# First mixer's projection: the values' projection in the keys' banks, three convolutions in a row, both norms after them, and the values' halves added per chunk

## The edit

The values are projected into `near` as soon as all keys are convolved, and the queries stay in `far`. VectorE starts with the keys' convolution; the rates' raw values are copied out of PSUM by ScalarE, and VectorE works on them after the keys. The three convolutions follow each other, then come the two reciprocals and norms. Sums of squares, rates and norms go to `far`, one bank or pair of banks each. Keys are turned in banks 0 and 1 of `near`, values in banks 2 and 3 (before: all four of `far`). The queries' norm is scattered in two parts with four sets of keys turned between them. GpSimd's addition of the values' two halves over all chunks at the end of the stage becomes one addition per chunk in the scan, into a tile of one chunk's size.

```diff
--- before.py
+++ after.py
@@ -268,7 +268,6 @@
         self.rows = [sb(f"rows{j}", [P, NCK, B, 2, CK]) for j in range(3)]
         self.project = sb("project", [D, 3, H, HD])
         self.k_toks, self.v_toks = (sb(n, [P, NCK, 2, P]) for n in ("k_toks", "v_toks"))
-        self.v_own = sb("v_own", [P, NCK, 2, OWN])
 
         self.token_rate, self.state_rate = sb("token_rate", [P, NCK, 2, H]), sb("state_rate", [P, 4, 2, NCK])
         self.w_in, self.w_out = sb("w_in", [P, B, STATE]), sb("w_out", [P, B, STATE])
@@ -370,7 +369,7 @@
         soft, rates = sb("soft", [P, 3, 2, L]), sb("rates", [P, 2, L])
         rate_wide = sb("rate_wide", [P, NCK, 8, CK])
         near, far = (local.enter_context(nc.psum_tensor(f"l0p_{n}", [P, BANKS, CH], F32)) for n in ("near", "far"))
-        bank_of = {K: near, Q: far, V: far}
+        bank_of = {K: near, Q: far, V: near}
 
         tap_ready = core.sem("l0p_tap_ready")
         rates_made, rates_read, rate_in, rate_soft = (core.sem(f"l0p_{n}") for n in ("rates_made", "rates_read", "rate_in", "rate_soft"))
@@ -405,8 +404,6 @@
                 fast.clear_halves(V, 2)
                 fast.clear_halves(Q, 3)
                 fast.draw_scan(order)
-                pool.wait_ge(v_kept, SETS)
-                nc.gpsimd.tensor_tensor(fast.v_own[:, :, :, :], fast.v_toks[:, :, :, 0:OWN], fast.v_toks[:, :, :, OWN:P], ALU.add)
 
             @block.tensor
             def _(pe):
@@ -423,21 +420,29 @@
 
                 def sum_squares(i):
                     pe.wait_ge(squared, i + 1)
+                    if i:
+                        pe.wait_ge(rooted, i)
                     for b in range(B):
-                        last = nc.tensor.matmul(near[:, 0, 0:L], fast.norm_sel[:, (7 - b) * H:(7 - b) * H + P], square[i][:, b, :],
+                        last = nc.tensor.matmul(far[:, 0, 0:L], fast.norm_sel[:, (7 - b) * H:(7 - b) * H + P], square[i][:, b, :],
                                                 start=b == 0, stop=b == B - 1)
                     last.then_inc(summed, 1)
 
-                def scatter_norms(i):
+                def scatter_norms(i, part):
 
                     pe.wait_ge(inverted, i + 1)
-                    for b in range(B):
-                        if b == 4:
-                            pe.wait_ge(normed, 2 * i + 1)
-                        last = nc.tensor.matmul(near[:, b // 2 % 2, b % 2 * L:(b % 2 + 1) * L], fast.norm_back[:, b, :], norm[:, i, :],
+                    if i or part:
+                        pe.wait_ge(normed, 2 * i + part)
+                    for b in range(4 * part, 4 * part + 4):
+                        last = nc.tensor.matmul(far[:, 2 + b // 2 % 2, b % 2 * L:(b % 2 + 1) * L], fast.norm_back[:, b, :], norm[:, i, :],
                                                 start=True, stop=True)
                         if b % 2:
                             last.then_inc(scattered, 1)
+
+                def turn_keys(sets):
+                    for s in sets:
+                        if s >= 2:
+                            pe.wait_ge(k_kept, s - 1)
+                        turn_set(K, near[:, s % 2, :], s).then_inc(k_turned, 1)
 
                 pe.wait_ge(weights_laid, 1)
                 project(K)
@@ -451,37 +456,36 @@
                 last.then_inc(rates_made, 1)
                 pe.wait_ge(rates_read, 1)
                 project(Q)
+                pe.wait_ge(convolved[K], BANKS)
+                project(V)
                 pe.wait_ge(norms_drawn, 1)
+                pe.wait_ge(convolved[Q], BANKS)
                 sum_squares(0)
                 pe.wait_ge(rates_drawn, 1)
                 pe.wait_ge(rates_ready, 1)
                 for at in range(4):
-                    nc.tensor.matmul(near[:, 3, at * 32:(at + 1) * 32], fast.state_sel[:, at, :],
+                    nc.tensor.matmul(far[:, 1, at * 32:(at + 1) * 32], fast.state_sel[:, at, :],
                                      rates[:, :, :].rearrange("p r (c l) -> p r c l", l=CK)[:, :, :, 0], start=True, stop=True)
                 pe.wait_ge(widened, 1)
                 for c in range(NCK):
-                    last = nc.tensor.matmul(near[:, 3, P + c * H:P + (c + 1) * H], rate_wide[:, c, :, :].rearrange("p s l -> p (s l)"),
+                    last = nc.tensor.matmul(far[:, 1, P + c * H:P + (c + 1) * H], rate_wide[:, c, :, :].rearrange("p s l -> p (s l)"),
                                             fast.token_sel[:, :, :, 0].rearrange("p g h -> p (g h)"), start=True, stop=True)
                 last.then_inc(rates_moved, 1)
-                scatter_norms(0)
-                pe.wait_ge(convolved[Q], BANKS)
-                project(V)
-                pe.wait_ge(normed, 2)
+                sum_squares(1)
+                scatter_norms(0, 0)
+                scatter_norms(0, 1)
+                scatter_norms(1, 0)
                 pe.wait_ge(fast.cleared, 2)
-                pe.wait_ge(rates_kept, 2)
-                for s in range(SETS):
-                    if s >= 2:
-                        pe.wait_ge(k_kept, s - 1)
-                    turn_set(K, near[:, 2 + s % 2, :], s).then_inc(k_turned, 1)
-                sum_squares(1)
-                scatter_norms(1)
+                pe.wait_ge(convolved[V], BANKS)
+                turn_keys(range(4))
+                scatter_norms(1, 1)
+                turn_keys(range(4, SETS))
                 pe.wait_ge(fast.cleared, 4)
-                pe.wait_ge(convolved[V], BANKS)
                 for s in range(SETS):
                     pe.wait_ge(v_ready, 2 * (s // 4 + 1))
-                    if s >= 4:
-                        pe.wait_ge(v_kept, s - 3)
-                    turn_set(V, far[:, s % 4, :], s).then_inc(v_turned, 1)
+                    if s >= 2:
+                        pe.wait_ge(v_kept, s - 1)
+                    turn_set(V, near[:, 2 + s % 2, :], s).then_inc(v_turned, 1)
 
             @block.scalar
             def _(act):
@@ -502,7 +506,13 @@
 
                 def root(i):
                     act.wait_ge(summed, i + 1)
-                    nc.scalar.sqrt(norm[:, i, :], near[:, 0, 0:L]).then_inc(rooted, 1)
+                    nc.scalar.sqrt(norm[:, i, :], far[:, 0, 0:L]).then_inc(rooted, 1)
+
+                def bend_values(g):
+                    act.wait_ge(convolved[V], 2 * (g + 1))
+                    for half in range(2):
+                        own = conv[V][64 * half:64 * half + 64, 2 * g:2 * g + 2, :, :].rearrange("p n t (c l) -> p (n t) c l", l=CK)
+                        nc.scalar.activation(fast.half(V, half, slice(4 * g, 4 * g + 4)), own, ACT.Silu).then_inc(v_ready, 1)
 
                 act.wait_ge(fast.weights_in, 16)
                 for j in (K, Q, V):
@@ -510,30 +520,29 @@
                 last.then_inc(weights_laid, 1)
                 act.wait_ge(tap_ready, 1)
                 tap(K)
+                act.wait_ge(rates_made, 1)
+                nc.scalar.copy(soft[:, 0].rearrange("p r l -> p (r l)"), far[:, 0, :]).then_inc(rates_read, 1)
+                tap(Q)
                 act.wait_ge(rate_in, 1)
                 nc.scalar.activation(soft[:, 1], soft[:, 1], ACT.Exp).then_inc(rate_soft, 1)
                 act.wait_ge(rate_soft, 1)
                 nc.scalar.activation(soft[:, 1], soft[:, 1], ACT.Ln, bias=1.0).then_inc(rate_soft, 1)
-                tap(Q)
+                tap(V)
                 silu(0, K)
+                silu(1, Q)
                 root(0)
                 act.wait_ge(rates_moved, 1)
-                nc.scalar.copy(fast.state_rate[:, :, :, :].rearrange("p a r c -> p (a r c)"), near[:, 3, 0:P]).then_inc(rates_kept, 1)
-                nc.scalar.copy(fast.token_rate[:, :, 0, :], near[:, 3, P:P + NCK * H].rearrange("p (c h) -> p c h", h=H)).then_inc(rates_kept, 1)
-                tap(V)
-                silu(1, Q)
+                nc.scalar.copy(fast.state_rate[:, :, :, :].rearrange("p a r c -> p (a r c)"), far[:, 1, 0:P]).then_inc(rates_kept, 1)
+                nc.scalar.copy(fast.token_rate[:, :, 0, :], far[:, 1, P:P + NCK * H].rearrange("p (c h) -> p c h", h=H)).then_inc(rates_kept, 1)
+                root(1)
+                bend_values(0)
+                bend_values(1)
                 for s in range(SETS):
                     act.wait_ge(k_turned, s + 1)
-                    nc.scalar.copy(four_chunks(fast.k_toks, s), near[:, 2 + s % 2, :].rearrange("p (c f) -> p c f", f=P)).then_inc(k_kept, 1)
-                root(1)
-                for g in range(2):
-                    act.wait_ge(convolved[V], 2 * (g + 1))
-                    for half in range(2):
-                        own = conv[V][64 * half:64 * half + 64, 2 * g:2 * g + 2, :, :].rearrange("p n t (c l) -> p (n t) c l", l=CK)
-                        nc.scalar.activation(fast.half(V, half, slice(4 * g, 4 * g + 4)), own, ACT.Silu).then_inc(v_ready, 1)
+                    nc.scalar.copy(four_chunks(fast.k_toks, s), near[:, s % 2, :].rearrange("p (c f) -> p c f", f=P)).then_inc(k_kept, 1)
```

(18 more changed lines are left out.)

## What the kernel has to compute

```python
q = l2norm(silu(short_conv(x @ Wq.T, cq)))   # short_conv: 4 taps along the tokens, plus its input
k = l2norm(silu(short_conv(x @ Wk.T, ck)))
v = silu(short_conv(x @ Wv.T, cv))           # the values have no norm
lr = softplus(x @ Wlr.T + BASE_LR)           # two rates for each token and head
_, o = lax.scan(step, (W_in0, W_out0), (q, k, v, lr) in 16 chunks of 16 tokens)
```

## The kernel as it stood

| | before |
|---|---|
| time, median of 3 runs | 993.18 us (992.81 to 997.11) |
| profiled execution: time | 993.18 us |
| profiled execution: span of the trace | 991.5 us |
| busy share over the span | PE 68%, DVE 64%, POOL 37%, ACT 34% |
| projection stage (`l0_project`) in the trace | 29.6 to 105.1 us |
| VectorE convolves keys / queries / values | 36.9-45.9 / 46.4-55.4 / 69.6-78.6 us |
| first tap of the keys out of ScalarE | 31.3 us |
| sum of squares, keys / queries (TensorE) | 49.9-55.8 / 82.8-86.4 us |
| rates moved by TensorE (L459, L463) | 1.0 and 3.7 us |
| VectorE multiplies the norm into keys / queries | 61.1-69.3 / 90.8-97.6 us |
| keys turned and copied (two banks) | 71.2-83.6 us, copies of 0.59 us |
| values turned and copied (four banks) | 95.5-100.1 us |
| a table load on ScalarE | 1.28 us |

### One profiled run, no edit

One profiled execution on the slowest core, in us unless ns is written; L12 is line 12 of the kernel. 1 busy time (PEld: TensorE's weight loads), 2 busy tenths in 40 slices (PEclk: granted clock), 3 DMA queues, 4 the chain that ended last, 5 costly groups with the idle time before them and its releaser, 6 DMA issues. The chain is left out here.

```text
span 991.5 us, 18972 instructions
## 1 busy us (share of the span) xinstructions
PE 671.7 (68%) x6876; PEld 514.3 (52%) x6876; DVE 631.2 (64%) x1684; ACT 340.4 (34%) x768; POOL 366.2 (37%) x483
## 2 busy tenths in 40 slices
PE   1487688888773455689999988064597742686674
PEld 1165566666551444577777768042475531355453
DVE  3674266666658767387777763567546647795795
ACT  1527111111112034466667643121134421551331
POOL 1540333333333045445645407354616650030231
PEclk9877555566755878699999999556889985887996
DMA  2000000000000040012000206173375523000000
GB/s 51 1 1 1 1 3 2 3 2 3 3 2 12 2 73 0 6 55 59 11 11 8 69 2 190 52 142 85 94 194 156 149 85 92 0 1 0 6 21 16
DMA packets 66286, 41.23 MB, mean 42 GB/s; under 512 B 11888, under 2 KB 64192, under 8 KB 66208
## 3 DMA queue, kind: packets, MB, share of 16 engines
q1 hardware_dynamic: 62432, 32.43, 13.6%
q0 software_dynamic: 3776, 7.78, 2.2%
HBM read 26.72 MB, written 13.47 MB: 41 GB/s over the span
## 5 line engine op out<-in xcount | busy, mean ns | idle before, releaser
L1656 ACT ACTIVATE l1a_weights<-l1a_score,l1a_low_top 128x128 f32<-128x128 f32 (+1 forms) x256 | 90.4, 425 | 37.7 <-DVE l1a_low_top L1688 35.9
L1688 DVE TENSOR_REDUCE l1a_low_top<-l1a_score 128x2 f32<-128x512 f32 (+1 forms) x96 | 66.1, 689 | 52.4 <-PE l1a_score L1565 51.6
L1520 POOL TENSOR_TENSOR l1a_q_of<-l1a_q_rows,l_quad_of 128x1024 fp32r<-128x1024 f32 x32 | 59.9, 1893 | 37.3 <-ACT l1a_q_rows L1645 37.3
L1711 DVE COPY l1a_weightsT<-l1a_flip 128x512 f32<-128x512 f32 x96 | 65.4, 682 | 0.6 <-PE l1a_flip L1600 0.5
L1562 PE MATMUL l1a_score<-l1a_k_rows,l1a_q_of 128*128 128x128 f32 (+1 forms) x256 | 52.4, 309 | 18.2 <-ACT l1a_weights L1656 11.0
L1200 POOL DMA_INDIRECT l_done<-l2e_done,l2r_rows x47 | 45.1, 959 | 43.7 <-DVE l2e_done L2403 43.1
L1600 PE MATMUL l1a_flip<-eye,l1a_weights 128*128 128x128 f32 x384 | 58.4, 275 | 0.1
L1562 PEld LDWEIGHTS l1a_score<-l1a_k_rows,l1a_q_of 128*128 128x128 f32 x256 | 37.7, 198 | 32.9 <-ACT l1a_weights L1656 20.9
L1600 PEld LDWEIGHTS l1a_flip<-eye,l1a_weights 128*128 128x128 f32 x384 | 46.6, 143 | 3.0 <-issue 0.6
L794 POOL TENSOR_TENSOR l0s_shared<-l0s_own,l0s_grown 128x512 f32<-128x512 f32 x16 | 17.1, 1072 | 82.7 <-ACT l0s_grown L784 82.7
L1183 POOL DMA_INDIRECT l_rows<-l2r_sent,l2r_slot x32 | 30.9, 966 | 29.0 <-DVE l2r_slot L1167 16.3
(11 more groups left out here) (525 smaller groups left out, 1944.1 us busy)
## 6 DMA issues: line engine op xcount, KB each, us to landing
l2e_wgu<-in_l_wgu SPq DMA_DIRECT2D x47, 128.0 KB, 2.1
l1e_w<-in_l_w SPq DMA_DIRECT2D x46, 128.0 KB, 2.3
l_rows<-l2r_rows SPq DMA_DIRECT2D x1, 3055.0 KB, 17.3
l2e_wd<-in_l_wd SPq DMA_DIRECT2D x47, 64.0 KB, 2.0
l2r_rows<-l_rows SPq DMA_DIRECT2D x3, 780.0 KB, 7.4
l2e_mixed<-l_done SPq DMA_DIRECT2D x8, 256.0 KB, 5.0
l_rows<-l1r_rows SPq DMA_DIRECT2D x1, 1483.5 KB, 11.1
l1r_rows<-l_rows SPq DMA_DIRECT2D x3, 387.0 KB, 4.2
```

The source lines that it names most:

```text
L1520: nc.gpsimd.tensor_tensor(q_of[i][:, 4 * g:4 * g + 4, :], rep(q_rows[:, g, :], 1, 4), rep(lat.quad_of[:, 0, 0:4], 2, L), ALU.mult).then_in ...
L1656: last = nc.scalar.activation(weights[s % 2][:, n * width:(n + 1) * width], score[s % 2][:, n * width:(n + 1) * width], ACT.Exp, bias=low_ ...
L1688: nc.vector.tensor_reduce(low_top[:, s % 2, 0:len(heads)], score[s % 2][:, :].rearrange("p (h k) -> p h k", k=key_tiles * P), AX.X, ALU.ma ...
L1711: nc.vector.tensor_copy(weightsT[s % 4][:, :], flip[s % 2][:, :]).then_inc(moved, 1)
```

## Measured

New time over old: 0.9848, so faster.

The changed kernel takes 979.14 us (median of 11 runs, 972.72 to 982.78) against 993.47 us for the kernel before, timed beside it (median of 12, 989.61 to 997.11). The ratio is 0.9848, with a 95% interval of 0.9826 to 0.9869, so the gain is 13 to 17 us. The profiled execution has a span of 976.3 us against 991.5.

A forecast was written before the change was run, and what follows sets the result against it. The projection stage was taken as bound by a relay of VectorE, TensorE and ScalarE, and at its end by GpSimd. 993.2 - 9.5 (stage) - 2.5 (clock) + 0.3 (additions) = 981.5 us, range 976 to 987.5.

The forecast's parts named there:

- The predicted stage: Projection stage, 29.6 to 105.1 us before the change: claimed to end some 9.5 us earlier, at about 95.5.
- The keys' convolution: VectorE in the projection stage: claimed to start once the first tap is out, at about 31.4 instead of 36.92 us.
- the rate work between the convolutions: VectorE in the projection stage: about 3 us, besides three convolutions of 8.95 us each.
- the keys' squares: ScalarE in the projection stage: claimed only at about 53 us, after table loads and the values' taps.
- the second sum of squares: TensorE in the projection stage: 3.6 us, after 5.85 for the first sum and 4.7 for the rates.
- the scattering: First norm on TensorE: claimed to follow the first sum, rates and second sum, at about 67 us.
- both norms with the four keys' sets between them: Late projection stage: norms and four sets of turned keys claimed to last from about 67 until about 88 us.
- the sets left after them: Stage's end: four keys' and eight values' sets, paced by ScalarE's copies at about 0.75 us each, until about 95.5.
- The reading that the three convolutions in a row close VectorE's waits: Projection stage: convolutions end near 61 instead of 78.6 us, and the 8.27 us idle before the second reciprocal goes.
- Clock of the scan's opening: Scan's opening products, 7.0 us at clock 0.50: may keep the higher clock without the idle; at best 3.4 us, counted 2.5.
- Additions in the scan: Sixteen additions of about 0.45 us on GpSimd: claimed to fit into its 36.8 us of idle time, costing 0.3 us.
- The slower end that the forecast warned of: Additions lengthen the scan's loop by 8 us, low-clock TensorE and ScalarE eat the stage's gain: about 998 us; slower, chance 0.03.

## Review

### Why the forecast was right, and which of its steps were not

**The main cause of the outcome.** Two of the change's parts act almost only together: the early start (VectorE convolves the keys before it prepares the rates) and the new order (the values in the keys' banks, three convolutions in a row, both norms behind them). The third part, the addition of the values' halves chunk by chunk in the scan, acts by itself. From the first tap on ScalarE to the scan's opening products the traces show:

| parts of the change in the kernel | stage us | opening us (granted clock) | ratio to before |
|---|---|---|---|
| none | 76.1 | 7.0 (0.50) | 1 |
| early start of the keys' convolution | 76.4 | 7.0 (0.50) | 0.9995 |
| new order | 77.3 | 7.0 (0.50) | 1.0000 |
| early start and new order | 67.4 | 7.0 (0.50) | 0.9914 |
| additions per chunk | 70.3 | 4.6 (0.78) | 0.9924 |
| new order and additions | 70.0 | 4.6 (0.78) | 0.9866 |
| all three | 63.2 | 3.7 (1.00) | 0.9848 |

With the early start alone, or the order alone, the kernel took what it took before, within 3 us; with both it was 0.86% faster (0.45 to 1.27 by the interval), and the stage 8.7 us shorter. The additions bring the rest: 4.2 us because nothing overlapped the one big addition (4.49 us), and 3.3 because TensorE's idle time before the scan fell from 6.0 to 0.9 us and its opening products kept the high clock. 8.7 + 4.2 + 3.3 = 16.2 us at the scan's first scores, where the trace shows 16.1.

How firm the 8.7 us are: in the two kernels with one part alone the first sum of squares and TensorE's products that move the rates ran longer than in the others, by up to 2.2 us (early start) and 2.9 us (order), at a lower granted clock. Taken off in full, that leaves the parts up to 1.9 and 1.7 us of their own, and still 5 of the 8.7 that come only of both together. Beside the additions, where the rates' products took 3.72 us each time, the order again changes next to nothing (70.3 and 70.0 us), and the early start on top of it 6.8 us. The early start with the additions but in the old order was not run.

The ratio of order and additions, 0.9866 (0.9825 to 0.9906), is lower than its stage explains; that of the additions alone (0.9900 to 0.9948) meets it only at the edge, though the two profiled spans are alike (988.0 and 987.7 us). By the kernels' times alone the early start would add nothing clear of noise beside the additions (0.9866 and 0.9848, with overlapping intervals); its 6.8 us are read from the traces. This difference stays open.

**Why they need each other.** The first norm is a chain over ScalarE and TensorE: rates' exponential and logarithm, silu, squares, a sum, a root, a scattering. In the old order VectorE has nothing to do meanwhile, once the queries are convolved. With the early start alone it waited 6.24 and 5.42 us in two places where it had waited 0.85 and 3.16, and the values' convolution began at 69.4 us as before (69.6). The new order puts the values' convolution, 9.0 us, into that wait. By itself it gains nothing either, since it puts the values' taps and a second sum of squares into the same chain, and the taps can't start before the keys' convolution has ended (45.9 us) and freed the banks: the first multiplication by a norm then came at 76.0 instead of 61.1 us. Only when the chain as a whole starts earlier is the filled wait worth something: in the changed kernel with the rates prepared ahead of the keys' convolution again, the scan started 6.7 us later. This account is read from the order of the rows; no run moved the taps or the second sum by themselves.

**The predicted stage, 9.5 us shorter: 12.8 measured.** The direction was right and the size too small. At the front, terms that were off cancelled. The keys' convolution was put at 31.4 us, since the second tap was taken for the first, and started at 29.83; the rate work between the convolutions was put at 3 us and took 1.8. On the chain that leads to the scattering, the keys' squares were put at 53 us and the first sum started at 51.52; but the second sum of squares, put at 3.6 us, took 5.39 at a granted clock of 0.70. So the scattering came at 66.70 us, where the forecast had put it (67), and that agreement is luck. The 3.3 us lie behind it: both norms with the four keys' sets between them took 19.2 us instead of 21 (66.7 to 85.9), and the sets left after them 6.1 instead of 7.5 (85.9 to 92.0). The forecast's own sum has a slip there: twelve sets at 0.75 us make 9.0 and not 7.5, which would have put the end at 97 and the gain at 8 us. It came out better because a set of the values took 0.66 us and because two of the last four keys' sets were turned under the last multiplications, so that ten were left. The table given ahead of the forecast has the mistake about the tap too: its 31.3 us for the first tap are the second tap's end.

**The reading that the three convolutions in a row close VectorE's waits: half right.** The 8.27 us before the second reciprocal did go, and a wait of 7.57 us before the first multiplication came. The forecast did say that the norms wouldn't follow at once, but be paced by TensorE and ScalarE. It added up the parts and did not say that neither would have paid alone.

**Clock of the scan's opening: 2.5 us counted, 3.3 measured.** The direction was shown by filling TensorE's idle time with products that nobody reads: the opening took 3.6 instead of 7.0 us at 1.00 instead of 0.50, with the same late start and the same addition on GpSimd beside. That the idle stretch is short isn't enough for the whole 3.3 us: with the additions alone, and with order and additions, TensorE stood idle for 1.30 and 0.93 us, and the clock fell 2.4 us into the opening, which took 4.6 us. In the changed kernel, after the same 0.93 us, it fell only behind the opening, at about 100 us. So at least 2.4 us came in each of the four kernels without the long idle stretch, and the last 0.9 hang on where the fall lands, which no run set by itself. By the Trainium skill, page "TensorE: Matmul & The Clock Gate", Part 1, the array runs at 1.2 GHz when it has been idle and at 2.4 GHz when it has been kept busy; the granted clock of 0.50 and 1.00 in these rows are those two levels, and the traces agree. The pair 7.0 and 3.7 us is the price here.

**Additions in the scan: 0.3 us counted, none measured.** They take 0.456 us each, and the idle time before GpSimd's outer product fell from 36.8 to 25.1 us. A chunk at the low clock takes 12.11 us in every kernel, with the additions in it or not. The slower end that the forecast warned of, sixteen additions with their waits at 0.5 us each, didn't come.

**The total.** 981.5 us was forecast, 979.14 measured: 11.7 us of gain against 14.3 by the medians and 15.1 by the ratio. The trace has a lead of 19.5 us after the first layer and 15.2 at the end, and neither of the differences behind the scan can be put down to a part of the change. 2.2 us come from a collision in the next stage (below). 4.4 us go in layer 3: from its recurrence's start to the last gate products 119.3 us before and 123.7 after, at a mean granted clock of 0.91 and 0.86. The code there is the same. The long form (123.8 to 124.1) appears also with the additions alone, with order and additions, with the order alone and with the early start alone; the short one (119.3 and 119.4) in the kernel before and with early start, order and the one addition, with or without the filling. No part of the change is in all of the long ones and in none of the short ones, so I take it for where the clock's falls and rises land in the stage; that wasn't tried by itself, and stays open.

### What to carry to other kernels

In a relay of engines as this one, work moved forward pays only if something useful fills the wait that it makes longer, and filling a wait pays only if the chain that ends it isn't lengthened by as much; so write down the chain between the engines first, and try such parts in pairs before one is thrown out as useless. An engine that finishes last and alone before a barrier costs its own time (4.2 us here) and then the low clock of TensorE's next products (2.4 to 3.4 us here). A bulk operation on a lightly used engine can be cut up into a loop's idle time, if the trace shows that idle time in every turn.

### What was not expected of the hardware

A `tensor_scalar` of 128x2048 on VectorE takes 1.2 us by itself, and 5.4 us when it is issued while GpSimd is in a `tensor_tensor` of the same size: it ends 1.1 us after that ends, as if it ran only then. This stage lies behind the scan and is the same in both kernels. Timelines of the stage behind the scan, before:

```profile
305.44 1.29 DVE L1000 TENSOR_SCALAR l0f_ints<-xnT,l0f_inv 128x2048 f32<-128x2048 f32 x1
305.75 5.33 POOL L945 TENSOR_TENSOR x_sb<-x_sb,l0f_bias 128x2048 f32<-128x2048 f32 x1 [5.90 <-DMA l0f_bias<-in_l_bias]
...
306.76 5.41 DVE L1001 TENSOR_SCALAR l0f_ints<-l0f_ints 128x2048 f32<-128x2048 f32 x1
...
312.20 2.29 DVE L1003 TENSOR_REDUCE l0f_stat<-l0f_square 128x256 f32<-128x2048 f32 x1
```

and with the change, where the DMA of the bias that GpSimd adds was issued later (3.5 us after the stage's first, 2.5 before), GpSimd started later and the second `tensor_scalar` slipped through:

```profile
288.15 1.29 DVE L1009 TENSOR_SCALAR l0f_ints<-xnT,l0f_inv 128x2048 f32<-128x2048 f32 x1
...
289.48 1.23 DVE L1010 TENSOR_SCALAR l0f_ints<-l0f_ints 128x2048 f32<-128x2048 f32 x1
289.49 5.58 POOL L954 TENSOR_TENSOR x_sb<-x_sb,l0f_bias 128x2048 f32<-128x2048 f32 x1 [6.91 <-DMA l0f_bias<-in_l_bias]
...
290.74 2.29 DVE L1012 TENSOR_REDUCE l0f_stat<-l0f_square 128x256 f32<-128x2048 f32 x1
292.94 3.21 DVE L1013 TENSOR_SCALAR l0f_ints<-l0f_ints 128x2048 f32<-128x2048 f32 x1
```

Here the reduction (2.29 us both times) wasn't held up, and the third `tensor_scalar` (1.22 us before) took 3.21, again until 1.1 us after GpSimd's end (295.07). GpSimd pays as well: its instruction took 5.33 and 5.58 us here, each time with a `tensor_scalar` under way at its start, and 4.51 in the kernel with the filling, where none was. Over the eight traces what it took beyond 4.51 us follows what the `tensor_scalar` under way still had to run: 0.2 us left, 4.56 and 4.58; 0.5 left, 4.88; 0.7 left, 5.08; 1.0 left, 5.33 and 5.34; 1.2 left, 5.58. So whichever of the two starts first holds the other up. Balance: 2.2 us in favour of the changed kernel's profile. In the kernel before and in five kernels with parts of the change undone the second `tensor_scalar` took 5.40 to 5.41 us, so the luck is that of one execution. The Trainium skill, page "GPSIMD Engine Reference", section 1, Specifications, says that GpSimd shares its SBUF interfaces with VectorE and that contention comes with some forms of VectorE's instructions (a two-port mode, or two inputs from SBUF); the trace agrees that it depends on the form: the `tensor_scalar` was held up for all of GpSimd's rest, the reduction not at all.

Where the granted clock falls and rises in a stage moves its length by microseconds: the same products for the rates took 3.72 us at 1.00 in one kernel and 5.22 at 0.70 in another. Differences of 2 to 3 us between two single traces, as that of the order alone (77.3 against 76.1), should not be read as an effect.
